# A pipeline of half-layers: the mixer's turn moved behind the projections on PE, and an end normalisation moved ahead of the mixer's statistics on DVE

## The edit

On PE, the transposes of the mixer's half (turn_mid) come after the projections of the new half and not before them. On DVE, the statistics of the mixer's half leave add_retention and become a function of their own, which is called after normalise_end. The orders of ScalarE and GpSimd stay: ScalarE still copies the mixer's turned half (turned_mid) before the values and gates (values_gates), and GpSimd still takes the ended half's roots before the mixer's.

```diff
@@ PE, half_layer
                 fill(h, 1)
+                if A:
+                    project(h)
                 if Dm:
                     turn_mid(h - 3)
-                if A:
-                    project(h)
                 fill(h, 2)
                 if Dm:
                     hidden(h - 3)
@@ DVE
                 c = m % 4
                 dve.wait_ge(wo_ps, m + 1)
                 V.tensor_tensor(flat(R[:, two(c)]), flat(R[:, two(c)]), bank[4][:, 0:T], ALU.add).then_inc(ret_added, 1)
+
+            def mid_statistics(m):
                 dve.wait_ge(ret_added, m + 1)
-                statistics(c, R, st, mv).then_inc(mid_stats, 1)
+                statistics(m % 4, R, st, mv).then_inc(mid_stats, 1)
@@ DVE, half_layer
                     add_retention(h - 2)
                 if Dm and h - 3 < HALVES - 4:
                     normalise_end(h - 3)
+                if C:
+                    mid_statistics(h - 2)
                 if h == HALVES + 2:
```

## The computation

```python
xn = _layernorm(x)
x = x + attention(xn) + ffn_of_experts0(xn)      # 16 heads, 8 experts + 4 zero experts
xn = _layernorm(x)
# L1_attn: four layers of retention and an FFN, on X = xn
for i in range(4):
    Yr = _retention(_layer_norm(X), Wq[i], Wk[i], Wv[i], Wg[i], Wo[i], ...) + X   # the mixer
    X = gelu(_layer_norm(Yr) @ W1[i]) @ W2[i] + Yr                                # the layer's end
x = x + X + experts1(xn)                          # 8 experts and a shared one, FFN 384
```

## Where the time went without the edit

| what | value |
|---|---|
| time, median of 3 runs (lowest to highest) | 391.45 us (390.69 to 392.94) |
| profiled execution: time, span of its slowest core | 392.24 us, 390.4 us |
| PE busy | 358.2 us (92%) |
| PE weight load busy | 277.1 us (71%) |
| DVE busy | 282.4 us (72%) |
| ScalarE (ACT) busy | 210.0 us (54%) |
| GpSimd (POOL) busy | 155.2 us (40%) |

### Its profile

The page is one execution under the profiler, slowest core; times in us unless marked ns, Lnnn a source line. Parts: engine busy times, 40 slices in busy tenths (PEclk is TensorE's granted clock), DMA queues, the critical chain, the costliest instruction groups (busy, mean ns, idle before and its releaser), DMA issues. The chain is left out here.

```text
span 390.4 us, 8499 instructions; the slowest of 8 cores (387.4 to 390.4 us)
## 1 busy us (share of the span) xinstructions
PE 358.2 (92%) x3188; PEld 277.1 (71%) x3188; DVE 282.4 (72%) x860; ACT 210.0 (54%) x388; POOL 155.2 (40%) x181
## 2 busy tenths in 40 slices
PE   7789978989999889898899999999999999999994
PEld 2557756556777665577688788778778788788773
DVE  3376998345799931568769788888779887897853
ACT  3445324755531186541455677655765667656552
POOL 4310540001020000053736767556756677575340
PEclk9899999999999998999989999999999999999999
DMA  7996000000000000000000000000000000000000
GB/s 213 311 328 242 2 0 2 3 2 0 2 0 2 3 0 2 2 2 2 3 0 2 2 3 0 2 3 3 0 2 2 3 0 2 3 1 16 15 1 29
DMA packets 3769, 11.73 MB, mean 30 GB/s; under 512 B 272, under 2 KB 2576, under 8 KB 3472
## 3 DMA queue, kind: packets, MB, share of 16 engines
q1 hardware_dynamic: 3728, 11.18, 9.1%
HBM read 10.66 MB, written 0.52 MB: 29 GB/s over the span
## 5 line engine op out<-in xcount | busy, mean ns | idle before, releaser
L565 PEld LDWEIGHTS ps<-s_ffn,hf 128*128 128x128 f32 x544 | 68.2, 192 | 19.1 <-issue 9.9
L565 PE MATMUL ps<-s_ffn,hf 128*128 128x128 f32 x544 | 73.4, 278 | 8.0 <-DVE acc L1308 3.0
L1116 POOL TENSOR_TENSOR ln_v<-mv,s_start 128x2 f32<-128x2 f32 x40 | 7.9, 196 | 137.2 <-DVE mv L1233 136.4
L1162 POOL TENSOR_TENSOR rr<-rv,s_start 128x16 f32<-128x16 f32 x16 | 46.3, 2895 | 29.8 <-DVE rv L1488 29.8
L557 PE MATMUL ps<-xnT_high,up_high 128*128 128x512 f32 x88 | 45.4, 515 | 5.3 <-DVE acc L1308 2.8
L1473 DVE TENSOR_TENSOR Pr<-ps,s_attn 128x512 f32<-128x512 f32 x64 | 39.7, 684 | 8.8 <-PE ps L809 8.7
L923 ACT ACTIVATE hf<-ps 128x512 f32<-128x512 f32 x32 | 19.0, 596 | 43.3 <-PE ps L559 43.1
L1043 ACT ACT_TABLE_LOAD x32 | 41.1, 1283 | 1.3 <-PEq L1645 0.7
L559 PE MATMUL ps<-xnT_high,low_ffn 128*128 128x512 f32 x88 | 35.2, 400 | 0.0
L558 PE MATMUL ps<-xnT_low,up_high 128*128 128x512 f32 x88 | 35.0, 398 | 0.0
L782 PE MATMUL ps<-s_attn,hT 128*128 128x256 f32 x128 | 30.4, 380 | 0.0
(11 more groups left out here) (147 smaller groups left out, 770.7 us busy)
## 6 DMA issues: line engine op xcount, KB each, us to landing
s_attn<-w_attn SPq DMA_DIRECT2D x1, 3402.0 KB, 22.3
s_ffn<-w_ffn SPq DMA_DIRECT2D x1, 2944.0 KB, 29.9
s_ffn<-w_ffn SPq DMA_DIRECT2D x2, 768.0 KB, 11.7
s_attn<-w_attn SPq DMA_DIRECT2D x1, 580.5 KB, 5.7
x_in<-x SPq DMA_DIRECT2D x2, 256.0 KB, 9.3
s_ffn<-w_ffn SPq DMA_DIRECT2D x2, 256.0 KB, 5.0
out<-R SPq DMA_DIRECT2D x4, 128.0 KB, 1.9
xh<-w_fold SPq DMA_DIRECT2D x1, 320.0 KB, 13.1
```

The lines of the kernel that those rows point to most:

```text
L565: last = mm(dst[:, i * P:(i + 1) * P], lhs[j][:, k * P:(k + 1) * P], rhs_blocks[j], start=(j == 0), stop=(j == n - 1))
L1162: G.tensor_tensor(rr[:, :], rv[:, :], W["minus_half"][:, :], ALU.pow).then_inc(var_root, 1)
```

## Expected

The prediction took TensorE (PE) to bound the kernel where the change acts. It summed 391.45 - 2.0 (xh) - 0.6 (xm) + 1.3 (later gelu and mixer's root) = 390.1 us, range 387.8 to 393.2.

## Measured

Change in run time: +0.56%.

The kernel after takes 395.11 us (median), the one before 392.89 us in the same comparison. The ratio is 1.0056, with a 95% interval of 1.0038 to 1.0073, so the change costs 0.56% or 2.2 us. Both medians are of all runs, some of them disturbed; the ratio is of undisturbed runs alone. The profiled execution of after took 393.92 us, its slowest core 392.1 us.

A forecast was written before the change was run, and what follows sets the result against it.

The forecast's parts named there:

- PE bounds the half-layers and gains only what it idles: Half-layers, second half of the span: TensorE (PE), busy for 92% of the span, can gain only its idle time.
- The smaller wait for xm: PE's wait for the mixer's xm, 2.9 us in five half-layers: 0.6 us of it was to be gained.
- the later root of the mixer's half would be mostly absorbed where DVE waits for PE anyway: DVE ahead of the gates' variances: root about 0.9 us later, mostly absorbed; 1.3 us together with PE's later gelu.
- strongest way to slower: Later root and variances delay DVE up to next xh, later gelu stops PE: 0.3 us each in twelve half-layers, worst +7.2.
- likely 394 us: Likely time if the strongest way to slower held; 391.45 + 7.2 us would be its worst case.
- xh can start about 0.4 us earlier: DVE's end normalisation, root ready at 272.72, xh began at 273.20: 2.0 us taken of PE's 3.1 us of waits.
- where the later turn costs PE: At the gelu, moved back some 0.8 us against 0.86 us slack: PE waits 0.2 us or so in some half-layers.

## Review

### Why the prediction was wrong

The measured loss is 0.56% (ratio 1.0056, interval 1.0038 to 1.0073), 2.2 us, where 390.1 us and a small gain were forecast from 391.45. By the ratio the time is 1.0056 x 391.45 = 393.6 us, outside the range of 387.8 to 393.2 us.

**The main cause** is in two parts, read from a stretch of eleven full half-layers, 135.80 us before and 138.05 after. Both halves of the change made something late: PE's the transposes (the turn) of the mixer's half, DVE's the statistics of it. With PE's half of the change alone the stretch was 137.02 us, so 1.22 us are PE's: turned behind the projections, the mixer's half is read again by the product `hidden` with only one piece of expert work between. In six half-layers PE's weight loads waited 0.4 us for ScalarE's copy of it, 2.4 us in all, and each of these six was 0.22 to 0.28 us longer than before. With the turn put between the two projections, still behind the first, that wait was gone and the stretch was 135.53 us. The other 1.03 us are DVE's: the statistics of the mixer's half now stand behind DVE's wait for the ended half's root, so the mixer's root and xm come later and hold up the variances that GpSimd's root of the gates (2.9 us) waits for. With the variances put ahead of xm the whole change gave 135.34 us.

**Right: PE bounds the half-layers and gains only what it idles.** Its busy share stayed at 92%. The smaller wait for xm, forecast to give 0.6 us, was also right: PE's rows of waits had 0.5 us for it in the full half-layers before and none after. The other 2.4 us of the 2.9 lie in the last half-layers, and stayed (2.7 us in all after).

**Failed, and the step that turned the sign: the later root of the mixer's half would be mostly absorbed where DVE waits for PE anyway.** The forecast put 1.3 us for it and for the later turn on PE together. The lateness was sized well: from DVE's addition of the feed-forward product into R to the variances it was 4.58 us on average before and 5.53 after, 0.95 us more, for a forecast of 0.9. But DVE's waits for PE's scores, 7.7 us before, were used up (0.6 us after), and from then on DVE set the start of xh. The price shows in two pairs of kernels that differ in DVE's half alone. With the variances ahead of xm, where the later root holds nothing up, DVE's half shortened the stretch by 1.87 us (137.21 to 135.34); with them behind, as in the change, it lengthened it by 1.03 (137.02 to 138.05). The later root thus cost the difference, 2.9 us, and PE's half 1.22 on top: 4.1 us where 1.3 were forecast. The prediction's strongest way to slower, that the later root and variances delay every DVE step up to the next xh, was the right path for this part; its likely 394 us was close to the 393.6 that the ratio gives. With DVE's half alone the kernel was 2.63% slower, because PE, turning xm ahead of the projections, waited for it 10.5 us. That is what PE's half hid, and why the halves do not add up.

**Near in size, wrong in its reading, and not seen in the change: "xh can start about 0.4 us earlier", worth 2.0 us of PE's waits for xh.** I read the 0.4 us from one half-layer. From the addition into R to the start of xh, the twelve half-layers of before show 2.39 us six times and 2.76 to 2.85 six times; after it is 2.38 or 2.39 in all. So the gain is nothing in half of them, where the ended half's root was already what xh waited for, and 0.4 us in the other half, where a piece of the second experts stood between (in the half-layer that I read, a sum into acc); 0.21 us on average. With the variances put ahead of xm the gain came, and only where there was one: DVE's half shortened the five such half-layers of the stretch by 1.86 us and the other six by 0.01, and PE's waits for xh fell from 3.0 to 1.4 us. That this is near 2.0 us is partly luck, as the forecast was a share of a wait and not a count of half-layers. In the change as made the late variances swallowed it, and PE's waits for xh rose from 3.1 to 3.6 us.

**Failed: where the later turn costs PE.** I looked for it at the gelu, by a slack of 0.86 us. PE's weight loads waited for the gelu's output 0.6 us before and 0.7 after, so that cost hardly came. I did not price the nearer use, the copy between the turn and `hidden`. In half-layer 14 the copy ended at 339.17 + 0.56 = 339.73 us and the weight load of `hidden` began at 339.78, after 0.39 us of idling. Also, the turn of the mixer's half had filled PE's time while ScalarE copied the new half: without it the projections waited 0.2 us in six half-layers, 1.1 us in all. With the turn between the projections this wait stayed and the stretch was still 0.27 us shorter than before, so it was not what made the change a loss.

The sum was to be -2.0 - 0.6 + 1.3 us. In the stretch it measured -1.87 for the earlier xh, +2.90 for the later root and +1.22 for PE's half with its smaller wait for xm in it, 2.25 in all; the half-layer ahead of it gave 0.24 us back, the tail took 0.30.

### What to carry to other kernels

When a transpose, its copy on another engine and the product that reads it are moved later as a group, price both ends: what the moved work used to cover, and how many instructions are left between it and its reader. When a step on an in-order engine is put behind a wait for another engine, follow what is queued behind it to the next time the first engine is needed, and see whether that chain feeds a slow instruction (here GpSimd's root of 2.9 us). Here that chain cost 2.9 us and hid a gain of 1.9 us; moving the variances ahead of the late step brought the gain back. Read a gain in every repetition of a loop before multiplying: half of these had a slack of 0.4 us and half of none. Try the halves of a combined change one by one: here 1.22 and 9.14 us alone made 2.25 together.

### What the runs showed that was not expected

The stretch of eleven half-layers repeats within 0.1 us between cores 3 and 7 of each of the seven kernels (135.80 and 135.80, 138.06 and 138.05, 137.05 and 137.02, 144.99 and 144.94, 135.37 and 135.34, 135.56 and 135.53, 137.24 and 137.21), although the spans of the cores of one execution differ by 2.5 us (after) to 4.7 us (PE's half alone with the variances ahead of xm). The granted clock was 1.00 there in all seven, while between 184 and 200 us, ahead of it, it ranged from 0.79 to 1.00 from core to core. The stretch orders kernels that the time of the slowest core can't tell apart with certainty. It is not the whole time, though: the two kernels with the variances ahead of xm, with DVE's half and without it, lost 0.8 us behind it, where PE waited 3.7 and 3.6 us for xm against 2.4 before, and so the whole change with that edit took as long as before (ratio 0.9998) at a stretch 0.46 us shorter.

The root of two columns on GpSimd takes 0.70 us and that of 16 columns 2.90 us (the profile's L1117 and L1162). They are small steps by their data, yet both set the order in which DVE can work: the first is most of the 0.86 us that DVE waits ahead of xh, the second of what follows the variances.
